# Gated attention in a four-layer program: a new order of work on TensorE, VectorE and ScalarE, and another lead-in

## The chip, the cores and the metric

The program runs on one core of one Trainium2 chip. The metric is the device time of one execution in microseconds (us), lower is better. The engines of a core have queues of their own and run side by side; they meet only at semaphores. Names as the profile has them: PE is TensorE (matmuls; PEld its weight loads), DVE is VectorE, ACT is ScalarE, POOL is GpSimd, SP issues the DMAs.

## What is computed

Four residual layers stand one after the other on x of 16 x 64 tokens by 256. Only the first is touched by the change:

```python
x = x + jnp.tanh(g_xattn[0]) * _L0_xattn_ref(_layernorm(x, axis=-1), ctx_2048, ...)   # this one
...
def _L0_xattn_ref(...):                     # s=64 tokens per batch, g=8 groups, 2 heads each, d=128
    ln_out = _ln(hidden_states, ln_w, ln_b)
    q = _fp8_linear_pertensor(ln_out, wq, wq_scale, q_in_scale)    # input rounded to fp8 first
    q = _ln(q, qln_w, qln_b)                                       # per head of 128
    k = _ln(_fp8_linear_pertensor(ln_out, wk, ...), kln_w, kln_b)
    v = _fp8_linear_pertensor(ln_out, wv, ...)
    core = _gqa(q, k, v)                                           # softmax attention
    qx = _ln(_fp8_linear_pertensor(ln_out, wqx, ...), qxln_w, qxln_b)
    kx, vx = jnp.split(jnp.einsum('bsi,oi->bso', cond, w_kv_x), 2, axis=-1)
    kx = _ln(kx, kxln_w, kxln_b)
    xout = _gqa(qx, kx, vx)                                        # attention over the context
    catq = _div_clamp_fp8(jnp.concatenate([core, xout]), proj_smooth)
    return jnp.einsum('bsi,oi->bso', catq, wproj) * (proj_in_scale * proj_w_scale)
```

The input of q, k, v and qx is the same row divided by four different scales ("kinds") and rounded to fp8 four times over. q, k and v are the own kinds, qx is the cross kind.

## The kernel before, in words

`gated_attention` keeps all 1024 tokens in SBUF. A **lead-in** makes LayerNorm rows, turns them on PE in four quarters of 256 tokens (into PSUM banks 4 to 7), applies the affine part (ACT, `lnT`), divides by the scale of each kind (ACT, `scaled16`, function `scale_rows(q)`), and rounds to fp8 (`quantise_rows(j)`, DVE, five instructions of `round_to_fp8`, lines 97 to 101, 128x2048 each: two chunks, four kinds, 256 tokens) into `xq`.

Then come 16 **half-steps** h = 0 to 15. Two of them form a group g = h // 2 with one set of weights: even g are the self-attention products (q, k, v), odd g the cross products (qx, and keys and values from the context). A half-step handles 512 tokens as four tiles i = 0 to 3:

- PE `project(h, i)` (line 242): the products of a tile into two PSUM banks, 0 and 1 for even i, 2 and 3 for odd i.
- ACT `squares` (line 418) sums squares per head, `copy_values` (426) takes the values out; POOL `rstd_of` makes the reciprocal deviation, an add (570) and a power (574).
- DVE `normalise(h, i)` (664 and 668): two multiplies, 128x512 of the first bank and 128x256 of the second, into `qn`.
- PE `turn_tile` (251, 254) turns `qn`; DVE `queries` (676, even i) and ACT `keys` (433, 437) take it out. Only then may `project` write these banks again.
- the unit u of 512 tokens by two query heads then goes through attention in two rounds r = 0, 1: PE `scores` (271), DVE `shift` (684, 690), ACT `exponent` (456), DVE `totals` (695, 697), POOL `normalise_probs` (579), PE `turn_probs` (281), ACT `probs_out` (463), PE `values` (301), ACT `take` (451), DVE `quantise(u, r)` (97 to 101, 128x1024), PE `outputs(u)` (315, 32 matmuls), DVE `add_outputs` (721).

In half-step h, the tiles of h stand between round 0 and 1 of unit h-1, and the end of unit h-2. Each engine has a function `step(h)` that writes this order out by hand; a semaphore makes each instruction wait for what it reads. DVE also prepares the next group's weights: in even half-steps `sum_weights` (632) and `centre_weights` (638), in odd ones `weights_low` (647, 649) and `output_weights_low` (655); ACT makes their high parts with `weights_high` (397) and `output_weights_high` (405). The layer ends with a tail; the next layer starts behind it.

## Time and profile before

| | us |
|---|---|
| median of 3 runs | 946.86 (945.33 to 949.88) |
| the profiled execution | 948.82 |
| its span, first to last instruction | 947.0 |
| lead-in and half-steps 0 and 1, to the first `normalise` of half-step 2 | 0 to 81.5 |
| half-steps 2 to 14 | 81.5 to 389.0 |
| half-step 15 and tail | 389.0 to about 431 |
| the three other layers | 431 to 947 |

Over the whole span PE is busy 89%, DVE 75%, ACT 57% and POOL 33%. These are averages over layers with different limits: in the layer that is changed DVE is the busiest engine. Its half-steps repeat, so one even and one odd half-step, read instruction by instruction, stand for the rest. "Half-step 8" below runs from 223.98 to 247.49 us and half-step 9 from 247.49 to 271.26, each from its first `normalise` to that of the next; the distance between two is called the period.

### The profile page before, as it was taken

What the parts mean: (1) busy time and instruction counts of PE and PEld (TensorE: products, weight loads), DVE (VectorE), ACT (ScalarE), POOL (GpSimd) and SP (SyncE); (2) the same over time, 40 slices, a digit from 0 to 9 for tenths busy, and PEclk for the clock granted to TensorE, in tenths of its full rate; (3) what the DMA queues carried; (4) which work ended last, traced back from release to release, by engine and by line L of the source; (5) the groups of instructions that cost most, each with busy time, mean ns of one, the idle gap of its engine ahead of it and who ended that gap; (6) DMA issues with size and microseconds to landing.
All of it is one profiled execution on the core that took longest, in us unless ns stands there. A gap on an engine that the chain in (4) does not pass through costs nothing. (4 is left out here: it accounts for less than half of the span.)

```text
span 947.0 us, 16909 instructions
## 1 busy us (share of the span) xinstructions
PE 839.7 (89%) x6150; PEld 674.0 (71%) x6152; DVE 713.9 (75%) x1135; ACT 539.0 (57%) x1579; POOL 312.9 (33%) x458
## 2 busy tenths in 40 slices
PE   1578988998899889976999999998999997999997
PEld 1567888777777787864778888885655554888886
DVE  7789899999999999798475555556698887466643
ACT  5667777777777777642543333322377775333332
POOL 1233334343434343323333333201233544042320
PEclk9989999999999999989999999999799998999999
DMA  4101010101010100006223333221000002101001
GB/s 159 45 2 67 2 67 2 68 1 68 2 67 2 67 2 24 1 2 229 81 73 119 116 116 116 67 66 65 3 2 1 2 1 68 34 33 49 18 0 45
DMA packets 13706, 46.26 MB, mean 49 GB/s; under 512 B 1952, under 2 KB 5376, under 8 KB 11328
## 3 DMA queue, kind: packets, MB, share of 16 engines
q1 hardware_dynamic: 13488, 45.27, 14.0%
q8 instruction: 43, 0.70, 0.3%
q14 instruction: 31, 0.25, 0.1%
q10 hardware_dynamic: 144, 0.03, 0.0%
HBM read 44.12 MB, written 1.18 MB: 48 GB/s over the span
## 5 line engine op out<-in xcount | busy, mean ns | idle before, releaser
L418 ACT ACTIVATE square<-ps 128x128 bf16<-128x128 f32 x384 | 100.7, 295 | 16.4 <-PE ps L242 16.2
L242 PE MATMUL ps<-wt_hi,xq 128*128 128x512 f32 (+1 forms) x256 | 88.2, 362 | 13.7 <-DVE wt_lo L649 12.4
L1335 POOL TENSOR_TENSOR moe_w_lo<-moe_w_all,moe_w_hi 128x384 fp32r<-128x384 f32 x48 | 56.5, 1211 | 122.5 <-ACT moe_w_hi L1438 122.5
L574 POOL TENSOR_TENSOR rstd<-rstd,half_neg 128x6 f32<-128x6 f32 x64 | 92.8, 1450 | 5.0
L1790 ACT ACTIVATE ca_probs<-ps 128x512 f32<-128x512 f32 x128 | 69.5, 595 | 31.0 <-PE ps L1706 30.0
L418 ACT ACTIVATION_READ_ACCUMULATOR square<-ps 128x1 f32 x384 | 85.9, 227 | 0.0
L242 PE MATMUL ps<-wt_lo,xq 128*128 128x512 f32 (+1 forms) x256 | 84.1, 349 | 0.0
L579 POOL TENSOR_TENSOR probs<-probs,total 128x512 f32<-128x512 f32 x32 | 37.7, 1179 | 139.0 <-DVE total L697 139.0
L1454 ACT CAST moe_in_hi<-moe_inner 128x512 fp32r<-128x512 f32 x48 | 29.8, 621 | 93.5 <-DVE moe_inner L1518 93.5
L1875 DVE TENSOR_REDUCE context_mx<-ps 128x4 f32<-128x1024 f32 x64 | 76.0, 1211 | 6.8 <-PE ps L1680 6.5
L1372 PE MATMUL ps<-moe_hT_hi,moe_w_hi 128*128 128x512 f32 x192 | 76.1, 396 | 5.0 <-POOL moe_w_lo L1335 4.4
L251 PE MATMUL ps<-ident,qn 128*128 128x128 f32 x256 | 42.8, 292 | 39.9 <-DVE qn L668 39.9
L1372 PE MATMUL ps<-moe_hT_hi,moe_w_lo 128*128 128x512 f32 x192 | 75.7, 394 | 0.0
L1372 PE MATMUL ps<-moe_hT_lo,moe_w_hi 128*128 128x512 f32 x192 | 75.5, 393 | 0.0
L1508 DVE TENSOR_TENSOR moe_act_g<-moe_act_g,ps 128x512 f32<-128x512 f32 x48 | 33.0, 688 | 54.7 <-PE ps L1372 54.6
L437 ACT ACTIVATE kT<-ps,vec 128x256 f32<-128x256 f32 x64 | 35.8, 560 | 63.8 <-PE ps L254 63.8
L242 PEld LDWEIGHTS ps<-wt_hi,xq 128*128 128x128 f32 x256 | 50.9, 199 | 21.6 <-DVE wt_lo L649 13.4
L315 PE MATMUL ps<-wp_hi,catq 128*128 128x256 f32 x240 | 61.4, 295 | 4.7 <-DVE catq L101 4.6
L1335 POOL TENSOR_TENSOR ffn_w_lo<-ffn_w_all,ffn_w_hi 128x384 fp32r<-128x384 f32 x28 | 34.5, 1260 | 84.7 <-ACT ffn_w_hi L1438 84.7
L664 DVE TENSOR_TENSOR qn<-ps,rstd 128x512 f32<-128x512 f32 x64 | 44.1, 688 | 22.9 <-POOL rstd L574 22.9
L251 PEld LDWEIGHTS ps<-ident,qn 128*128 128x128 f32 x256 | 29.4, 146 | 44.8 <-DVE qn L668 43.5
L315 PE MATMUL ps<-wp_lo,catq 128*128 128x256 f32 x240 | 59.9, 288 | 0.0
(230 smaller groups left out, 2455.8 us busy)
## 6 DMA issues: line engine op xcount, KB each, us to landing
moe_w_all<-in_experts SPq DMA_DIRECT2D x8, 1152.0 KB, 6.0
w_in<-in_wt SPq DMA_DIRECT2D x8, 1024.0 KB, 5.7
moe_shares<-route_rows SPq DMA_DIRECT2D x14, 384.0 KB, 3.7
wp_in<-in_wp SPq DMA_DIRECT2D x8, 512.0 KB, 3.5
moe_shares<-route_rows SPq DMA_DIRECT2D x14, 256.0 KB, 3.8
ffn_codes<-in_codes SPq DMA_DIRECT2D x8, 384.0 KB, 3.2
ffn_w_scales<-in_code_scales SPq DMA_DIRECT2D x8, 384.0 KB, 3.8
moe_shares<-route_rows SPq DMA_DIRECT2D x14, 128.0 KB, 3.2
```

The source lines that it names most:

```text
L242: last = mm(ps[:, first + bank, col:col + width], left[:, c, tokens], w[:, c, wcol:wcol + width], start=(j == 0), stop=(j == len(steps) - 1))
L251: last = nc.tensor.transpose(ps[:, bank, j * P:j * P + P], qn[:, i % 2, j, :], ident[:])
L315: last = mm(ps[:, out_bank(u) + j, q * HID:q * HID + HID], catq[:, f // HPG, f % HPG, t * P:t * P + P], w[:, f, :], start=(n == 0), stop=( ...
L418: last = nc.scalar.activation(square[:, i % 2, j, :], ps[:, bank, (j % 4) * P:(j % 4) * P + P], ACT.Square, scale=float(HD) ** -0.5, accum ...
L437: nc.scalar.activation(kT[:, :, t * P:t * P + P], ps[:, PROJ + 2 * (i % 2) + 1, 0:2 * P].rearrange("p (r n) -> p r n", r=2), ACT.Identity, ...
L574: nc.gpsimd.tensor_tensor(rstd[:, i % 2, :], rstd[:, i % 2, :], k.half_neg[:, 0:6], ALU.pow).then_inc(s["rstd_ready"], 1)
L579: nc.gpsimd.tensor_tensor(probs[:, r], probs[:, r], total[:, r, :].unsqueeze(2).broadcast_to([P, 8, SEQ]), ALU.mult).then_inc(s["probs_rea ...
L664: nc.vector.tensor_tensor(qn[:, i % 2, 0:4, :], ps[:, bank, :].rearrange("p (h d) -> p h d", h=4), rstd[:, i % 2, 0:4].unsqueeze(2).broadc ...
L1335: last = nc.gpsimd.tensor_tensor(w_lo[:, b, cols], w_all[:, b, cols], w_hi[:, b, cols].bitcast(F32), ALU.subtract)
L1372: last = mm(ps[:, bank, :], w[:, b, col:col + P], h[:, c, tokens], start=(n == 0), stop=(n == len(steps) - 1))
L1790: nc.scalar.activation(probs[:, head, :], ps[:, B_BANK + n % 3, :], ACT.Exp, scale=float(C_DIM) ** -0.5).then_inc(s["b_taken"], 1)
L1875: nc.vector.tensor_reduce(dst, ps[:, bank:bank + 2, :].rearrange("p e (q l) -> p e q l", q=CH), AX.X, ALU.max).then_inc(s["a_taken"], 1)
```

## The change

It has three parts.

**Another order in `step(h)`** of PE, ACT and DVE, for h from 1 on. PE: `outputs(h-2)` comes ahead of `turn_probs(h-1, 0)`. ACT: `weights_high(g+1, 1)` ahead of `keys(h, 1)`, `exponent(h-1, 1)` ahead of `probs_out(h-1, 0)`, and between the two `output_weights_high(g)` or `weights_high(g+1, 0)`; `probs_out(h-2, 1)` ahead of `copy_values(h, 1)`. DVE: `quantise(h-2, 1)` directly behind `totals(h-1, 0)`, the two halves of `weights_low` side by side, `normalise(h, 2)` and `(h, 3)` side by side and the two `add_outputs` behind them, `totals(h-1, 1)` ahead of `centre_weights(g+1, 1)` or `output_weights_low(g)`.

**One multiply in `normalise`** instead of two: 128x768 over both banks.

**The lead-in.** The kinds are numbered anew, so that the own ones are 0 to 2. `quantise_rows(0)` to `(3)` round the three own kinds of a quarter (128x1536); `quantise_rows(4)` rounds the cross kind of all tokens (128x2048) in half-step 1. `quantise_rows(2)` moves ahead of half-step 0. Half-step 0 has an order of its own, and its tiles 2 and 3 use banks 4 to 7. `acc` shares the memory of `h_rows`.

```diff
+        def bank_of(h, i):
+            return PROJ + 2 * (i % 2) + (4 if h == 0 and i >= 2 else 0)
...
             def project(h, i):
...
-                if n >= 2:
+                if h == 0 and i >= 2:
+                    pe.wait_ge(s["affine_done"], CH * 2 * (i - 1))
+                elif h == 1 and i < 2:
+                    pe.wait_ge(s["tk_copied"], i + 1)
...
+                if h == 0:
+                    project(h, 0)
+                    project(h, 1)
+                    project(h, 2)
+                    turn_tile(h, 0)
+                    project(h, 3)
+                    for i in range(1, 4):
+                        turn_tile(h, i)
+                    return
...
+                if is_unit(h - 2):
+                    outputs(h - 2)
                 if is_unit(h - 1):
                     turn_probs(h - 1, 0)
-                if is_unit(h - 2):
-                    outputs(h - 2)
...
                 if j > 0:
                     dve.wait_ge(s["quantised"], j)
-                round_to_fp8(nc, chain, scaled16[:, j % 2], power16[:], xq[:, :, :, ...])
+                if j < 4:
+                    dve.wait_ge(s["scaled"], 8 * j + 2 * OWN)
+                    round_to_fp8(nc, chain, scaled16[:, j % 2, :, 0:OWN], power16[:, :, 0:OWN], ...)
+                else:
+                    dve.wait_ge(s["scaled"], 32)
+                    round_to_fp8(nc, chain, scaled_cross[:], power16[:]..., xq[:, OWN])
...
             def normalise(h, i):
...
-                nc.vector.tensor_tensor(qn[:, i % 2, 0:4, :], ps[:, bank, :]...,
-                                        rstd[:, i % 2, 0:4]..., ALU.mult)
                 dve.wait_ge(s["v_copied"], n + 1)
-                nc.vector.tensor_tensor(qn[:, i % 2, 4:6, :], ps[:, bank + 1, 0:256]...,
-                                        rstd[:, i % 2, 4:6]..., ALU.mult
+                both = ps[:, bank:bank + 2, :].rearrange("p b (h d) -> p (b h) d", d=HD)
+                nc.vector.tensor_tensor(qn[:, i % 2], both[:, 0:6], rstd[:, i % 2]..., ALU.mult
                                         ).then_inc(s["normed"], 1)
...
+                if h == 0:
+                    normalise(h, 0)
+                    normalise(h, 1)
+                    queries(h, 0)
+                    normalise(h, 2)
+                    quantise_rows(3)
+                    normalise(h, 3)
+                    queries(h, 2)
+                    for c in range(CH):
+                        sum_weights(1, c)
+                        centre_weights(1, c)
+                    ...                          # ctx_lo, as before
+                    return
...
-                if h == 0:
-                    quantise_rows(2)
+                if h == 1:
+                    quantise_rows(4)
+                if is_unit(h - 2):
+                    quantise(h - 2, 1)
                 if ahead and h % 2 == 0:
                     sum_weights(g + 1, 0)
-                    centre_weights(g + 1, 0)
...
-                if is_unit(h - 2):
-                    quantise(h - 2, 1)
                 if is_unit(h - 1):
                     shift(h - 1, 1)
+                if ahead and h % 2 == 0:
+                    centre_weights(g + 1, 0)
```

What this makes of the queues, at three places. First VectorE in an even half-step, from `totals(h-1, 0)` (the first two rows) on. Before:

```order
L695 TENSOR_REDUCE total<-probs 128x8
L697 RECIPROCAL total<-total 128x8
L632 TENSOR_REDUCE w_mean<-w_in 128x6
L638 SCALAR_TENSOR_TENSOR w_in<-w_mean,w_in 128x768
L97 TENSOR_SCALAR scaled<-scaled 128x1024
L98 TENSOR_SCALAR power<-scaled 128x1024
L99 TENSOR_SCALAR power<-power 128x1024
L100 TENSOR_TENSOR scaled<-scaled,power 128x1024
L101 TENSOR_TENSOR catq<-scaled,power 128x1024
L684 TENSOR_REDUCE mx<-ps 128x8
```

Now:

```order
L740 TENSOR_REDUCE total<-probs 128x8
L742 RECIPROCAL total<-total 128x8
L97 TENSOR_SCALAR scaled<-scaled 128x1024
L98 TENSOR_SCALAR power<-scaled 128x1024
L99 TENSOR_SCALAR power<-power 128x1024
L100 TENSOR_TENSOR scaled<-scaled,power 128x1024
L101 TENSOR_TENSOR catq<-scaled,power 128x1024
L679 TENSOR_REDUCE w_mean<-w_in 128x6
L729 TENSOR_REDUCE mx<-ps 128x8
L735 TENSOR_TENSOR probs<-ps,mx 128x512
L685 SCALAR_TENSOR_TENSOR w_in<-w_mean,w_in 128x768
```

The rounding (97 to 101) that PE's `outputs` waits for moved ahead of the weight sum and the centring.

Second TensorE in the middle of a half-step, behind the last product of `project(h, 3)`. The difference, around the 32 matmuls of `outputs` (their first and their last row stand):

```order
 L242 MATMUL ps<-wt_hi,ctx_lo 128x512
-L281 MATMUL ps<-ident,probs 128x128 x4
 L315 MATMUL ps<-wp_hi,catq 128x256
...
 L315 MATMUL ps<-wp_lo,catq 128x256
+L281 MATMUL ps<-ident,probs 128x128 x4
 L251 MATMUL ps<-ident,qn 128x128 x4
```

The four turns of the probabilities went from ahead of `outputs` to behind it.

Third VectorE in the lead-in, now, from the third quarter's rounding on to the start of the weight sums of group 1:

```order
L97 TENSOR_SCALAR scaled<-scaled 128x2x768
L98 TENSOR_SCALAR power<-scaled 128x2x768
L99 TENSOR_SCALAR power<-power 128x2x768
L100 TENSOR_TENSOR scaled<-scaled,power 128x2x768
L101 TENSOR_TENSOR xq<-scaled,power 128x2x3x256
L714 TENSOR_TENSOR qn<-ps,rstd 128x768 x2
L721 TENSOR_SCALAR qT<-ps,vec 128x4x2x64
L714 TENSOR_TENSOR qn<-ps,rstd 128x768
```

The third quarter is now rounded ahead of the first `normalise`; the fourth stands behind these rows, between `normalise(0, 2)` and `normalise(0, 3)`.

## Rows read from the trace of the kernel before

**Rows 1.** Busy time by stretch: us, engines' busy us (instructions), PE clock, DMA share, GB/s
```profile
25.20:81.50 56.30, 39.96 (x284) 34.08 (x284) 45.79 (x59) 39.41 (x171) 18.27 (x21) 0.88 0.12 44
81.50:389.00 307.50, 277.23 (x2648) 243.67 (x2648) 281.25 (x451) 230.98 (x946) 125.44 (x130) 0.98 0.08 30
```

**Rows 2.** DVE groups, 81.5 to 389: busy us, mean ns, idle before and releaser
```profile
L664 DVE TENSOR_TENSOR qn<-ps,rstd 128x512 f32<-128x512 f32 x52 | 35.8, 688 | 12.0 <-POOL rstd L574 12.0
...
L98 DVE TENSOR_SCALAR power<-scaled 128x1024 uint16<-128x1024 uint16 x26 | 20.5, 789 | 0.9
...
L99 DVE TENSOR_SCALAR power<-power 128x1024 bf16<-128x1024 bf16 x26 | 11.1, 427 | 0.9
```

**Rows 3.** DVE in time, half-step 8: start us, duration us, instruction, idle before
```profile
223.98 0.68 DVE L664 TENSOR_TENSOR qn<-ps,rstd 128x512 f32<-128x512 f32 x1
224.58 0.41 DVE L668 TENSOR_TENSOR qn<-ps,rstd 128x256 f32<-128x256 f32 x1
224.91 0.68 DVE L684 TENSOR_REDUCE mx<-ps 128x8 f32<-128x512 f32 x1
...
228.71 0.90 DVE L632 TENSOR_REDUCE w_mean<-w_in 128x6 f32<-128x768 f32 x1
...
230.65 0.41 DVE L97 TENSOR_SCALAR scaled<-scaled 128x1024 bf16<-128x1024 bf16 x1
...
233.89 0.68 DVE L684 TENSOR_REDUCE mx<-ps 128x8 f32<-128x512 f32 x1
...
247.49 0.69 DVE L664 TENSOR_TENSOR qn<-ps,rstd 128x512 f32<-128x512 f32 x1 [1.21 <-POOL rstd L574]
```

**Rows 4.** POOL in time, half-step 8, same columns
```profile
228.87 1.04 POOL L579 TENSOR_TENSOR probs<-probs,total 128x512 f32<-128x512 f32 x1 [3.36 <-DVE total L697]
...
235.72 1.32 POOL L574 TENSOR_TENSOR rstd<-rstd,half_neg 128x6 f32<-128x6 f32 x1
242.34 1.20 POOL L579 TENSOR_TENSOR probs<-probs,total 128x512 f32<-128x512 f32 x1 [5.30 <-DVE total L697]
244.37 0.70 POOL L570 TENSOR_TENSOR rstd<-sumsq,eps 128x6 f32<-128x6 f32 x1 [0.83 <-ACT square L418]
245.15 2.30 POOL L574 TENSOR_TENSOR rstd<-rstd,half_neg 128x6 f32<-128x6 f32 x1
```

**Rows 5.** PE in time, from half-step 8 to the start of half-step 10, same columns
```profile
232.48 0.60 PE L281 MATMUL ps<-ident,probs 128*128 128x128 f32 x4
234.03 0.38 PE L315 MATMUL ps<-wp_hi,catq 128*128 128x256 f32 x1 [0.95 <-DVE catq L101]
...
237.96 0.60 PE L251 MATMUL ps<-ident,qn 128*128 128x128 f32 x4
...
239.36 1.16 PE L301 MATMUL ps<-pT,v_rows 64*128 64x128 f32 x16
240.45 0.50 PE L242 MATMUL ps<-wt_hi,xq 128*128 128x512 f32 x1
...
264.52 0.50 PE L242 MATMUL ps<-wt_hi,xq 128*128 128x512 f32 x1 [0.36 <-DVE wt_lo L647]
```

**Rows 6.** ACT in time, half-step 8, same columns
```profile
227.10 1.57 ACT L451 ACTIVATE scaled<-ps,r_smooth 128x256 bf16<-128x256 f32 x4
```

**Rows 7.** DVE in time, half-step 9, same columns
```profile
252.84 1.53 DVE L647 TENSOR_TENSOR wt_lo<-w_in,wt_hi 128x512 fp32r<-128x512 f32 x1
...
265.31 1.22 DVE L655 TENSOR_TENSOR wp_lo<-wp_in,wp_hi 128x1024 fp32r<-128x1024 f32 x1 [0.84 <-ACT wp_hi L405]
```

**Rows 8.** DVE in time, half-steps 0 to 2, same columns
```profile
35.97 0.69 DVE L97 TENSOR_SCALAR scaled<-scaled 128x2048 bf16<-128x2048 bf16 x1
...
41.62 0.94 DVE L632 TENSOR_REDUCE w_mean<-w_in 128x6 f32<-128x768 f32 x1
...
58.60 0.69 DVE L664 TENSOR_TENSOR qn<-ps,rstd 128x512 f32<-128x512 f32 x1
...
81.51 0.68 DVE L664 TENSOR_TENSOR qn<-ps,rstd 128x512 f32<-128x512 f32 x1
```

More of the change, by code:

```diff
@@ L150, in gated_attention @@
         catq = sb("catq", [P, 2, HPG, 512], F32R)
-        acc = sb("acc", [P, TILES, HID], F32)
+        acc = h_rows
         out_scale = sb("out_scale", [P, 1], F32)
@@ L219, in project @@
                 n, par = 4 * h + i, h // 2 % 2
[L220 removed]
+                first, tokens = bank_of(h, i), slice((4 * (h % 2) + i) * P, (4 * (h % 2) + i) * P + P)
                 if i == 0 and h % 2 == 0:
@@ L466, in step @@
                 g, here = h // 2, is_unit(h)
+                if h == 0:
+                    affine_rows(3)
+                    squares(h, 0)
+                    copy_values(h, 0)
+                    squares(h, 1)
+                    copy_values(h, 1)
+                    scale_rows(3)
+                    keys(h, 0)
+                    squares(h, 2)
+                    copy_values(h, 2)
+                    keys(h, 1)
+                    squares(h, 3)
+                    copy_values(h, 3)
+                    keys(h, 2)
+                    keys(h, 3)
+                    weights_high(1, 0)
+                    act.wait_ge(s["c_in"], 16)
+                    for c in range(CH):
+                        nc.scalar.copy(ctx_hi[:, c, :], ctx_in[:, c, :]).then_inc(s["c_high"], 1)
+                    return
                 if here:
@@ L479, in step @@
                     take(h - 2, 1)
+                if h % 2 == 1 and g + 1 < GROUPS:
+                    weights_high(g + 1, 1)
                 if here:
                     keys(h, 1)
-                if h % 2 == 1 and g + 1 < GROUPS:
-                    weights_high(g + 1, 1)
-                if h % 2 == 0 and h > 0 and g + 1 < GROUPS:
-                    weights_high(g + 1, 0)
-                if h == 0:
-                    scale_rows(3)
                 if here:
@@ L494, in step @@
                 if is_unit(h - 1):
+                    exponent(h - 1, 1)
+                if h % 2 == 1 and g < GROUPS:
+                    output_weights_high(g)
+                if h % 2 == 0 and h > 0 and g + 1 < GROUPS:
+                    weights_high(g + 1, 0)
+                if is_unit(h - 1):
                     probs_out(h - 1, 0)
-                    exponent(h - 1, 1)
                 if here:
@@ L499, in step @@
                     keys(h, 3)
-                if h == 0:
-                    weights_high(1, 0)
-                if h == 0:
-                    act.wait_ge(s["c_in"], 16)
-                    for c in range(CH):
-                        nc.scalar.copy(ctx_hi[:, c, :], ctx_in[:, c, :]).then_inc(s["c_high"], 1)
-                if h % 2 == 1 and g < GROUPS:
-                    output_weights_high(g)
                 if is_unit(h - 1):
@@ L547, in _ @@
                 weights_high(0, c)
-            scale_rows(1)
-            scale_rows(2)
+            for q in (1, 2):
+                affine_rows(q)
+                scale_rows(q)
             for h in range(UNITS):
@@ L788, in step @@
                     queries(h, 2)
-                if ahead and h % 2 == 1:
-                    weights_low(g + 1, 1)
                 if ahead and h % 2 == 0:
                     sum_weights(g + 1, 1)
+                if is_unit(h - 1) and h < LAST:
+                    totals(h - 1, 1)
+                if ahead and h % 2 == 0:
                     centre_weights(g + 1, 1)
@@ L795, in step @@
                     output_weights_low(g)
-                if is_unit(h - 1) and h < LAST:
-                    totals(h - 1, 1)
-                if h == 0:
-                    quantise_rows(3)
-                    for c in range(CH):
-                        dve.wait_ge(s["c_high"], c + 1)
-                        nc.vector.tensor_tensor(ctx_lo[:, c, :], ctx_in[:, c, :], ctx_hi[:, c, :].bitcast(F32), ALU.subtract
-                                                ).then_inc(s["c_low"], 1)
                 if is_unit(h - 1) and h < LAST:
```

78 lines of the change are left out of this document (47 added, 31 removed).

## The prediction

> **What bounds the kernel now.** I read the busy times by stretch first, to see which engine is full where the change is; then VectorE's groups, for what it waits for; then half-steps 8 and 9 instruction by instruction. Between 81.5 and 389 us DVE is busy 281.25 of 307.50 us and PE 277.23 [rows 1]. The stretch holds 13 half-steps (2 to 14), so the period is 307.5/13 = 23.65 us, of which DVE works 21.6 and idles 2.0. 12.0 us of the 26 us of idle time stand ahead of `normalise`, released by POOL's power [rows 2]. So the reader sees two loops of nearly one length. One is DVE's own queue. The other goes `normalise`, `quantise(h-2, 1)`, PE `outputs`, turns, `values`, `project` of the next half-step, squares, power, `normalise`. Both must be shorter for a gain.
>
> In half-step 8 PE starts `outputs` at 234.03 after 0.95 us of waiting for the rounding on DVE, and `project` of half-step 9 at 240.45, 16.47 after the half-step's start [rows 5]. POOL's add follows 3.92 later, its power ends at 247.45, and DVE starts at 247.49 after idling 1.21 [rows 3, 4].
>
> POOL and DVE hold each other up here. `normalise_probs` takes 1.04 beside DVE's weight sum, which itself takes 0.90 as usual. The one at 242.34 takes 1.20 and DVE's line 98 averages 0.789 over 26 where line 99, the same size, averages 0.427; the trace has it at either 0.43 or 1.15, so half of them lose about 0.7 [rows 2 to 4]. Line 647 took 1.53 over such a POOL instruction in half-step 9 [rows 7]. The power at 245.15 took 2.30 against 1.32 at 235.72 [rows 4], under the rounding's long last instructions.
>
> **The change part by part.** I count from the first `normalise` of a half-step, N = 0, in us.
>
> *One multiply for two.* The pair takes 0.60 + 0.33 from start to start [rows 3]. 256 columns more on the first cost 0.27, the second less its fixed 0.06. So one instruction of 768 is 0.87: 0.06 saved, four times a half-step, 0.25. The waits gain nothing, since the values are copied long before the power ends.
>
> *Even half-step.* DVE: `normalise` 0.87, `shift` 1.3, `normalise` 0.87, `queries` 0.7, `totals` 0.83 end at 4.6. Now `quantise(h-2, 1)` follows, which takes 233.89 - 230.65 = 3.24 undisturbed [rows 3]. Its input, ACT's `take`, was ready at 228.67, 4.69 after the start [rows 3, 6], so it waits about 0.1. And POOL's `normalise_probs(h-1, 0)`, which lay beside the weight sum, now falls on it: +0.7. It ends at 8.7, against 9.9 before. PE's `outputs` is free to start at about 8.8 in self groups, where `project(h, 3)` ends at 8.5 (232.48 [rows 5]), and at 9.5 in cross groups, where it ends at 9.4; before it started at 10.05. 3.9 of `outputs`, 0.55 `turn_probs`, 1.3 turns of two tiles, 1.1 `values`: the next `project` starts at 15.75 or 16.45, where it was 16.47 [rows 5]. DVE goes on: sum 0.95, shift 1.3, centring 0.95, two `normalise` 1.75, two adds 1.25, `queries` 0.7, sum 0.95, `totals` 0.85, centring 0.9, rounding 3.24 + 0.7 = 22.2. The two short waits for POOL between its third and fourth `normalise` go, since both powers are done by then.
>
> *Odd half-step.* The same start; rounding ends at 8.7; it was already disturbed on line 647, so the collision is only moved. Both halves of `weights_low` 2.45, `shift` 1.3, two `normalise`, adds and `queries` 3.7, `totals` 0.85, `output_weights_low` 1.15, rounding 3.95: 22.3. The 0.84 of waiting for the high part [rows 7] goes, as ACT makes it before, not behind, the keys. The price lies on PE: `weights_high` (1.25) now stands ahead of `keys(h, 1)`, and with it `project(h, 3)`, `outputs` starts at 9.4 and the next `project` at 16.4; before, 17.0 (264.52 [rows 5]).
>
> *Both loops together.* From `project` to the next `normalise` the shortest way is 3.92 + 0.20 + 0.1 + 1.32 + 0.1 = 5.65 [rows 4], 0.4 more for a cross group's wider products, and up to 1.2 more where the power meets the end of the rounding, as at 245.15. Even self: 15.75 + 5.65, under DVE's 22.2: 22.3. Even cross: the powers come late, 22.9. Odd self, followed by cross products: 16.4 + 6.05 + 0.75 = 23.2. Odd cross: 22.6. Mean 22.75, against 23.65: 0.9 by 13 half-steps is **11.7 us**. DVE alone as the bound, 22.25, would give 18; the full contention on every power, 23.4, would give 3.
>
> *Lead-in and half-steps 0 and 1.* A rounding of 128x2048 takes 41.62 - 35.97 = 5.65 [rows 8], one of 1024 3.24, so one of 1536 about 4.45 (mean of the two). Four of these and one of 5.65 are 23.45 against 4 x 5.65 = 22.6: work is moved, not removed. The first `project` comes 1.2 to 1.4 earlier. `normalise(0, 0)` then waits for two roundings and lands at 32.8, was 32.5. Free banks let PE project tiles 2 and 3 early, but ACT squares tile 2 only behind its scaling, to about 37, so DVE idles some 3.5 ahead of `normalise(0, 2)`. By this count the next half-step starts at about 55.4, was 58.60, and its extra rounding of 5.65 takes that back: half-step 2 at 80.7, was 81.51 [rows 8]. **0.8 us**, with 3 either way, since PE is idle longer and its clock is the least certain here (granted 0.88 in this stretch [rows 1]).
>
> *Half-step 15 and tail.* No weights are prepared, and in ACT the turned probabilities and keys stand behind the last output weights: `scores(15, 0)` comes about 0.3 later. **-0.3**. The other layers keep their order. The later use of `h_rows` as `acc` and its zeroing, now behind the turned rows at about 14.5, has until half-step 2: nothing.
>
> Sum: 11.7 + 0.8 - 0.3 = 12.2 us. On the profiled execution's 948.8 that gives 936.6; the median of the runs lies 1.96 below that execution, so 934.7.
>
> The Trainium skill (SBUF — State Buffer, Who interferes with whom) says that a VectorE instruction in a two-port mode, or with two SBUF inputs, and a GpSimd instruction that reads SBUF exclude each other for a whole instruction, and that a reduction never contends. The trace agrees: 1.04 and 0.90 side by side, 0.43 stretched by 0.7. It speaks against moving the rounding under `normalise_probs` in even half-steps: by it the sum is as above, without it 0.7 x 6 = 4 us larger.
>
> **The rivals.**
>
> *DVE is all that counts* (more gain). If the powers start in the gaps between the rounding's instructions, the period is 22.25 and the lead-in gives its 1 to 3: 18 + 2, about 928. For: DVE is busy 281.25 of 307.50 [rows 1]. Against: the 12.0 us ahead of `normalise` [rows 2].
>
> *The gain is given back by contention* (same). Moved earlier, the rounding meets POOL twice a half-step and the power once more: period 23.4, 3 us; 944. For: 245.15 [rows 4]. Against: half-step 9 bears such a collision already, on line 647 [rows 7], and is only 0.26 longer than half-step 8.
>
> *Slower.* ACT becomes the late one: in odd half-steps the keys of tile 1 wait behind the weights, and `output_weights_high` waits for all of `outputs` (it overwrites what `outputs` reads), with `probs_out(h-1, 0)` queued behind it and PE's `values` behind that. I count the two chains from the end of `outputs` as equal: ACT 1.05 + 0.65 + 0.2, PE 0.55 + 1.3. If the end of `outputs` reaches ACT late, or `outputs` starts 1.3 later than counted, each odd half-step loses over 1 us against before, in place of gaining 0.6 in `project`'s start, and with half-step 1 filled by 5.65 more rounding the sum is 7 x 1.0 lost and 3 from the lead-in: about 957. It decides from 1.3 us on.
>
> *The reordering does nothing*, as PE's loop keeps 23.65 through another wait: 946.
>
> **How the numbers follow.** Forecast (gain 5 to 17) 0.62: 934.7. More gain 0.14: 928. Contention or nothing 0.17: 944 to 946. Slower 0.07: 957. Leaving out the slower case and parts of the outer ones gives 927 to 945. Half a per cent (4.7 us, about what a measurement can tell) is 942.1 and 951.6: faster 0.77, same 0.17, slower 0.06.
>
> **What would show it.** Right: the distance between first `normalise` instructions falls to 22.2 to 23.3; idle ahead of `normalise` falls from 12.0; `outputs` starts 8.8 to 9.6 after the half-step; line 98 averages near 1.1, since both roundings are hit; no wait ahead of `output_weights_low`. Half-step 2 starts at 78 to 84, and from there the other layers shift as a block. Wrong: a new wait of over 0.5 us ahead of `values` or `keys`, a period over 23.5, or another layer changing its length.

## The result and the profile after

The changed kernel took 942.83 us (median of 15 runs, 941.3 to 946.4) against 947.26 for the kernel before, measured beside it: a ratio of 0.9962, 95% interval 0.9948 to 0.9976. It is faster, by 2.3 to 4.9 us. 934.7 was forecast, in a range of 927 to 945, with 12.2 us of gain: the direction held and the median lies in the range, but the gain is a third of what was forecast.

Busy time of the changed kernel by stretch. Its first three stretches are the lead-in with half-steps 0 and 1, half-steps 2 to 14, and half-step 15 with the tail; the fourth is the three other layers. The second line answers to the second of [rows 1], the columns are the same (us, busy us and instructions of PE, PEld, DVE, ACT, POOL, PE clock, DMA share, GB/s):

```profile
22.30:81.11 58.81, 40.65 (x284) 35.30 (x284) 46.43 (x57) 41.55 (x176) 22.55 (x20) 0.79 0.13 46
81.11:385.50 304.39, 276.08 (x2648) 241.39 (x2648) 277.07 (x398) 234.57 (x948) 133.53 (x130) 0.99 0.08 29
385.50:427.50 42.00, 32.33 (x332) 28.92 (x332) 37.69 (x58) 21.10 (x65) 12.73 (x15) 0.96 0.01 1
427.50:940.80 513.30, 482.32 (x2870) 360.77 (x2872) 328.57 (x519) 232.01 (x367) 151.28 (x283) 0.98 0.19 60
```

Half-steps 2 to 14 take 304.4 us where they took 307.5. DVE works 4.2 us less and idles 1.1 us more. Half-step 2 begins at 81.11, was 81.51; the last half-step with its tail is as long as before (42.0). The rest of the span's difference, 2.7 us, lies in the three layers that nobody touched: 513.2 us here, 515.9 in the profile of before, and between 511.1 and 516.6 in the profiles of the first experiments. So a span compares badly here, and I read the attention layer's half-steps.

The groups of DVE in that stretch, to be held against [rows 2]:

```profile
L714 DVE TENSOR_TENSOR qn<-ps,rstd 128x768 f32<-128x768 f32 x52 | 48.8, 951 | 17.8 <-POOL rstd L616 17.8
...
L98 DVE TENSOR_SCALAR power<-scaled 128x1024 uint16<-128x1024 uint16 x26 | 19.8, 760 | 0.9
L97 DVE TENSOR_SCALAR scaled<-scaled 128x1024 bf16<-128x1024 bf16 x26 | 18.8, 723 | 4.3 <-ACT scaled L473 4.3
...
L99 DVE TENSOR_SCALAR power<-power 128x1024 bf16<-128x1024 bf16 x26 | 11.1, 427 | 0.9
```

The wait ahead of `normalise`, which was to go, grew from 12.0 to 17.8 us. Where it comes from shows at one place, the end of half-step 6. POOL first, then DVE (start us, duration us, instruction, idle before):

```profile
195.62 0.52 POOL L612 TENSOR_TENSOR rstd<-sumsq,eps 128x6 f32<-128x6 f32 x1 [1.48 <-ACT square L440]
196.21 2.31 POOL L616 TENSOR_TENSOR rstd<-rstd,half_neg 128x6 f32<-128x6 f32 x1
```

```profile
196.11 1.22 DVE L101 TENSOR_TENSOR catq<-scaled,power 128x1024 fp32r<-128x1024 bf16 x1
...
198.55 0.96 DVE L714 TENSOR_TENSOR qn<-ps,rstd 128x768 f32<-128x768 f32 x1 [1.22 <-POOL rstd L616]
```

The power starts 0.1 us after DVE began line 101. It takes 2.31 us where one alone takes 1.32: the 1.12 us that are left of line 101's row, and 1.18 more. DVE, now done, idles 1.22 us for it. All powers of the changed kernel that start so, six in this stretch, take 2.30 or 2.31. [Rows 3, 4] show the same picture at 245.15 in the kernel before. While the two meet, a half-step is DVE's queue plus about 1.2 us, and a PE that is a little earlier or later changes nothing.

The section on the chip says that the engines meet only at semaphores. Here they also meet without one, as in the rows above: no semaphore holds the power until line 101 is done.

And a wait that the prediction had not named, in half-step 9 (PE, then DVE):

```profile
261.05 1.16 PE L314 MATMUL ps<-pT,v_rows 64*128 64x128 f32 x16 [0.41 <-DVE h_rows L766]
...
262.14 0.50 PE L255 MATMUL ps<-wt_hi,xq 128*128 128x512 f32 x1
```

```profile
259.63 1.27 DVE L766 TENSOR_TENSOR h_rows<-h_rows,ps 128x512 f32<-128x512 f32 x2
```

`values(h-1, 0)` writes the banks that `outputs(h-2)` filled, so it waits until `add_outputs` has read them, and the adds now stand behind both `normalise`. The list of waits has 11 of them in the stretch, of up to 0.4 us each, 4.1 us in all:

```profile
PE ps L314 <- DVE h_rows L766: 4.1, 11, 0.4
```

### The profile page after: what moved, and what is told of

Same layout as the page of the kernel before. It is cut to its first block and busy times, and to the rows that moved or that the text cites. A ratio compares the mean times of both kernels' runs of the same rounds, so it can differ in the third digit from the quotient of the medians.

```text
span 940.8 us, 16853 instructions
## 1 busy us (share of the span) xinstructions
PE 834.9 (89%) x6150; PEld 669.7 (71%) x6152; DVE 707.2 (75%) x1076; ACT 542.3 (58%) x1579; POOL 324.7 (35%) x458
## 3 DMA queue, kind: packets, MB, share of 16 engines
HBM read 44.12 MB, written 1.18 MB: 48 GB/s over the span
## 5 line engine op out<-in xcount | busy, mean ns | idle before, releaser
L616 POOL TENSOR_TENSOR rstd<-rstd,half_neg 128x6 f32<-128x6 f32 x64 | 96.3, 1504 | 5.0
L621 POOL TENSOR_TENSOR probs<-probs,total 128x512 f32<-128x512 f32 x32 | 45.9, 1435 | 119.6 <-DVE total L742 119.6
L440 ACT ACTIVATION_READ_ACCUMULATOR square<-ps 128x1 f32 x384 | 83.6, 218 | 0.0
L714 DVE TENSOR_TENSOR qn<-ps,rstd 128x768 f32<-128x768 f32 x64 | 60.1, 951 | 28.0 <-POOL rstd L616 28.0
L612 POOL TENSOR_TENSOR rstd<-sumsq,eps 128x6 f32<-128x6 f32 x64 | 23.3, 364 | 105.7 <-ACT square L440 105.7
L328 PE MATMUL ps<-wp_hi,catq 128*128 128x256 f32 x240 | 59.0, 286 | 0.3 <-DVE catq L101 0.3
L1578 DVE TENSOR_TENSOR moe_in_lo<-moe_inner,moe_in_hi 128x512 fp32r<-128x512 f32 x48 | 33.9, 706 | 33.1 <-ACT moe_in_hi L1509 33.1
```

What stands on the lines that cost most here:

```text
L328: last = mm(ps[:, out_bank(u) + j, q * HID:q * HID + HID], catq[:, f // HPG, f % HPG, t * P:t * P + P], w[:, f, :], start=(n == 0), stop=( ...
L440: last = nc.scalar.activation(square[:, i % 2, j, :], ps[:, bank, (j % 4) * P:(j % 4) * P + P], ACT.Square, scale=float(HD) ** -0.5, accum ...
L616: nc.gpsimd.tensor_tensor(rstd[:, i % 2, :], rstd[:, i % 2, :], k.half_neg[:, 0:6], ALU.pow).then_inc(s["rstd_ready"], 1)
L621: nc.gpsimd.tensor_tensor(probs[:, r], probs[:, r], total[:, r, :].unsqueeze(2).broadcast_to([P, 8, SEQ]), ALU.mult).then_inc(s["probs_rea ...
L714: nc.vector.tensor_tensor(qn[:, i % 2], both[:, 0:6], rstd[:, i % 2].unsqueeze(2).broadcast_to([P, 6, HD]), ALU.mult).then_inc(s["normed"], 1)
```

## The experiments

Each kernel's own comparison with the kernel before is the ratio; the last column is read from its profile, from the first `normalise` of half-step 2 to that of half-step 15 (307.5 in the kernel before). Ratios are to be compared and not medians, since the kernel before, run again beside each group, had a median of 947.54 (x), 947.06 (y), 947.14 (w) and 944.77 (v). The recorded expectations speak of theories: Q, VectorE's own queue sets the length of a half-step; L, a loop through PE sets it; P, POOL's power, held up by the rounding, sets it. A single one of these 13 half-steps is now and then about 1 us longer than its likes, before and after alike, so differences under 1.5 us in this column say little.

| kernel | median us | ratio, 95% interval | half-steps 2 to 14, us |
|---|---|---|---|
| changed kernel | 942.83 | 0.9962 (0.9948 to 0.9976) | 304.4 |
| x1 multiply alone | 944.22 | 0.996 (0.9945 to 0.9976) | 304.3 |
| x2 lead-in alone | 946.67 | 0.9987 (0.9962 to 1.0012) | 307.0 |
| x3 order alone | 951.92 | 1.003 (1.0001 to 1.006) | 307.7 |
| x4 low weights late | 943.01 | 0.9955 (0.9929 to 0.9981) | 304.0 |
| y1 changed, split | 937.09 | 0.9882 (0.9837 to 0.9928) | 300.4 |
| y2 changed, no add | 928.45 | 0.9804 (0.975 to 0.9859) | 293.7 |
| y3 changed, small multiply | 938.58 | 0.9913 (0.9882 to 0.9945) | 301.3 |
| y4 changed, adds early | 948.83 | 1.0023 (0.9997 to 1.005) | 313.0 |
| w1 before, split | 942.63 | 0.9959 (0.9943 to 0.9974) | 305.4 |
| w2 before, no add | 936.71 | 0.989 (0.9865 to 0.9915) | 299.0 |
| w3 changed, split, no add | 926.11 | 0.9789 (0.9757 to 0.9821) | 292.6 |
| w4 changed, split, add on ACT | 933.84 | 0.9864 (0.9818 to 0.991) | 295.3 |
| v1 multiply alone, no add | 936.21 | 0.9905 (0.9869 to 0.9942) | 297.6 |
| v2 order alone, no add | 932.5 | 0.9873 (0.9837 to 0.9909) | 295.9 |

### The parts of the change, one at a time

**x1, the multiply alone.** The kernel before with this edit in `normalise`:

```diff
-                nc.vector.tensor_tensor(qn[:, i % 2, 0:4, :], ps[:, bank, :]..., rstd[:, i % 2, 0:4]..., ALU.mult)
-                nc.vector.tensor_tensor(qn[:, i % 2, 4:6, :], ps[:, bank + 1, 0:256]..., ALU.mult).then_inc(...)
+                both = ps[:, bank:bank + 2, :].rearrange("p b (h d) -> p (b h) d", d=HD)
+                nc.vector.tensor_tensor(qn[:, i % 2], both[:, 0:6], rstd[:, i % 2]..., ALU.mult).then_inc(...)
```

> The kernel before with the one change that normalise multiplies 128x768 at once. Theory Q (VectorE's own queue sets the period of a half-step): 0.06 us saved 64 times, so 3 to 4 us faster than before. Theory L (a loop through PE sets it: project, squares, POOL's power, normalise, and back over the adds and values to the next project): normalise itself ends only 0.04 earlier, so 0 to 1.5 us faster, and the idle time of VectorE ahead of normalise grows by what is saved.

Its ratio, 0.996, is that of the whole change, and its half-steps 2 to 14 are as short. The total is what theory Q forecast. The wait ahead of `normalise`, which by theory L should have grown by what was saved, 3.2 us, is 13.0 us against 12.0:

```profile
L667 DVE TENSOR_TENSOR qn<-ps,rstd 128x768 f32<-128x768 f32 x52 | 49.6, 955 | 13.0 <-POOL rstd L574 12.9
```

Half-step by half-step the picture is less clean. DVE works 0.24 us less in each, and three of the four kinds are about 0.14 shorter (table under x3). Even half-steps of self groups are 0.8 shorter in two of three cases, since the power there now starts ahead of line 101 and not under it; and one half-step of the kernel before was one of the long ones. So part of x1's 3.2 us is a shift of phase that nobody had counted. Three other pairs of kernels that differ in the multiply have half-steps shorter by 0.11 (v1 and w2), 0.17 (y2 and v2, which differ in the lead-in too) and 0.19 (changed kernel and x3, likewise).

**x2, the lead-in alone.** The new lead-in and half-step 0, the old order from half-step 1 on, two multiplies.

> The new lead-in and half-step 0, with the old order from half-step 1 on and the two multiplies of before. Both theories: half-step 2 begins within 1 us of 81.5 (the profile of the changed kernel has 81.11), the total within 1.5 us of before. If the lead-in's free banks were worth something that the new order of half-step 1 took back, half-step 2 would begin at 79 or earlier.

No measurable difference. Its half-step 2 began at 83.52, later than either expectation. PE's clock in half-step 1 can differ that much: in x1, whose lead-in is that of before, half-step 2 began at 85.19 and not at 81.51. Between 75 and 80 us the profile of before and that of x1 read:

```profile
75.00:80.00 5.00, 5.00 (x31) 3.93 (x31) 4.26 (x7) 4.53 (x23) 2.18 (x3) 1.00 0.42 144
```

```profile
75.00:80.00 5.00, 5.00 (x27) 3.94 (x26) 3.11 (x6) 3.63 (x7) 0.14 (x1) 0.57 0.02 5
```

The third number from the end is the clock: 1.00 (2.4 GHz) in the one, 0.57 in the other, that is near its lower level of 1.2 GHz for most of the stretch. PE had waited for DVE in both, up to 2.5 and 2.3 us at a time. v1, the other kernel with the old lead-in and one multiply, began half-step 2 at 84.17, with a clock of 0.62 in this stretch, so the multiply may have a part in it; that isn't shown. A lead-in's worth of under 3 us can't be read from one profile, and x2's interval (3.5 us less to 1.1 us more) is all that is known.

**x3, the order alone.** PE, ACT and DVE in the new order from half-step 1 on, the old lead-in, two multiplies.

> The new order of PE, ACT and DVE from half-step 1 on, with the old lead-in and the two multiplies. My recorded sum would have 8 to 9 us from it. Theory L: the order makes outputs start earlier, but the adds now stand behind both normalise and gate values, and the power meets the rounding: within 1.5 us of before, with half-steps of self groups at even h about 1 us shorter and those of cross groups not shorter.

This was the term from which 8 to 9 us were forecast. Alone it is no faster, rather slower (ratio 1.003), though its half-steps 2 to 14 are as long as before; the rest of the ratio lies outside them. The distances from one first `normalise` to the next, in us, for the four kinds of half-step (typical value; h mod 4):

| | 0: even, self | 1: odd, self | 2: even, cross | 3: odd, cross |
|---|---|---|---|---|
| forecast | 22.3 | 23.2 | 22.9 | 22.6 |
| before | 23.5 | 23.8 | 23.6 | 23.9 |
| changed | 22.0 | 23.7 | 24.0 | 23.8 |
| x3, order alone | 22.2 | 23.9 | 24.1 | 24.05 |
| x1, multiply alone | 22.7 | 23.65 | 23.4 | 23.75 |

The even half-steps of self groups gained a little more than forecast; the odd ones gained nothing, and the even ones of cross groups lost 0.4.

**x4, less DVE work ahead of the adds in odd half-steps.**

```diff
                 if ahead and h % 2 == 1:
                     weights_low(g + 1, 0)
-                    weights_low(g + 1, 1)
...
                 if here:
                     queries(h, 2)
+                if ahead and h % 2 == 1:
+                    weights_low(g + 1, 1)
```

> The changed kernel, with the second half of weights_low put back behind queries(h, 2), so that in odd half-steps 1.2 us less of DVE work stands ahead of the two adds. Theory L: values, and with it the next project, start 0.4 to 0.7 us earlier after the half-step's first normalise (16.74 and 17.12 in the changed kernel), over 6 or 7 odd half-steps 2 to 4 us faster than the changed kernel, near 939. Theory Q: the same work in another order on VectorE, no change, near 943; and slower if PE then waits for the low weights.

No change, as theory Q had it, but not for that reason alone: the adds' wait went from the odd half-steps (0.41 us to 0.12), and another took its place. PE now waits for the low weights ahead of the next half-step's first product, here in half-step 5:

```profile
167.86 0.50 PE L255 MATMUL ps<-wt_hi,xq 128*128 128x512 f32 x1 [0.73 <-DVE wt_lo L694]
```

So x4 doesn't tell what the adds' wait is worth.

### The power under the rounding

**y1, the last rounding instruction in two halves**, in the changed kernel, so that POOL can get in between:

```diff
-    chain(nc.vector.tensor_tensor(out, y, e, ALU.subtract))
+    nc.vector.tensor_tensor(out[:, 0], y[:, 0], e[:, 0], ALU.subtract)
+    chain(nc.vector.tensor_tensor(out[:, 1], y[:, 1], e[:, 1], ALU.subtract))
```

> The changed kernel with the last instruction of each rounding (line 101, 128x1024, 1.22 us) split into two of 128x512, so that POOL can start between them. Theory P (POOL's power, held up by DVE's long rounding instructions, sets the next normalise): the power at the start of even half-steps of self groups, 2.30 us in the changed kernel, takes 1.7 or less, the wait ahead of normalise falls by 0.4 to 0.6 in half-steps where it is 1.2 now, 2 to 5 us faster than the changed kernel. Theory Q (VectorE's queue): 0.06 us added 32 times, up to 2 us slower.

An instruction more on the busiest engine, and the kernel is faster: 0.9882 against 0.9962 for the changed kernel. The same place as above, the end of half-step 6, POOL and DVE of y1:

```profile
193.82 0.52 POOL L612 TENSOR_TENSOR rstd<-sumsq,eps 128x6 f32<-128x6 f32 x1 [1.47 <-ACT square L440]
194.41 1.77 POOL L616 TENSOR_TENSOR rstd<-rstd,half_neg 128x6 f32<-128x6 f32 x1
```

```profile
194.31 0.69 DVE L765 TENSOR_TENSOR catq<-scaled,power 128x512 fp32r<-128x512 bf16 x1
194.92 0.69 DVE L766 TENSOR_TENSOR catq<-scaled,power 128x512 fp32r<-128x512 bf16 x1
...
196.22 0.96 DVE L714 TENSOR_TENSOR qn<-ps,rstd 128x768 f32<-128x768 f32 x1 [0.61 <-POOL rstd L616]
```

The power waits for one half, takes 1.77 where it took 2.31, and DVE idles 0.61 where it idled 1.22. Theory P expected 1.7 or less, and 0.4 to 0.6 off the wait. The sum of the waits ahead of `normalise` in the stretch is 12.3 us, was 17.8, and half-steps 2 to 14 are 4.0 us shorter. The rest of the 7.6 us between the two ratios lies where the profile of one run can't show it; the two intervals taken together allow 3 us as well.

**y2, no add of epsilon.** In the changed kernel, POOL's power reads the sum of squares directly. The epsilon of the head norms is left out, and ACT, which waited for the add before it wrote the sums again, waits for the power:

```diff
-    nc.gpsimd.tensor_tensor(rstd[:, i % 2, :], sumsq[:, i % 2, :], k.eps[:, 0:6], ALU.add).then_inc(s["rstd_step"], 1)
-    pool.wait_ge(s["rstd_step"], n + 1)
-    nc.gpsimd.tensor_tensor(rstd[:, i % 2, :], rstd[:, i % 2, :], k.half_neg[:, 0:6], ALU.pow)...
+    nc.gpsimd.tensor_tensor(rstd[:, i % 2, :], sumsq[:, i % 2, :], k.half_neg[:, 0:6], ALU.pow)...
```

> The changed kernel, which leaves out the add of epsilon on POOL ahead of the power in the head norms (64 instructions of 0.2 us and their meetings with DVE). Theory P: from project to the next normalise 0.3 to 1.0 us less in each half-step, 4 to 9 us faster than the changed kernel, until VectorE's queue bounds at a period of about 22.2 to 22.6. Theory Q: no change.

Ratio 0.9804: some 14 us less than the changed kernel, more than the upper end of what theory P expected. The end of half-step 6 again, POOL and DVE:

```profile
190.81 1.64 POOL L612 TENSOR_TENSOR rstd<-sumsq,half_neg 128x6 f32<-128x6 f32 x1 [1.47 <-ACT square L440]
```

```profile
191.30 1.22 DVE L101 TENSOR_TENSOR catq<-scaled,power 128x1024 fp32r<-128x1024 bf16 x1
192.49 0.96 DVE L710 TENSOR_TENSOR qn<-ps,rstd 128x768 f32<-128x768 f32 x1
```

From the squares to the root 1.64 us pass, where the add, the gap and the power took 2.90. Only 0.27 of the difference is the add itself, undisturbed, with its gap; the rest is meetings avoided, as the power now starts before line 101 and not 0.1 us after its start. DVE doesn't wait here at all. At the end of odd half-steps of self groups it still does, 1.22 us: there the power takes the add's place under line 101.

**y3, the probabilities' multiply made small.** In the changed kernel, POOL's `normalise_probs` multiplies 8 columns in place of 512. The rest of the normalisation of the probabilities is left out.

> The changed kernel, which leaves out most of POOL's multiply of the probabilities (8 columns in place of 512, so 0.1 us in place of 1.2 to 1.9). If the meetings of this multiply with the rounding are the price that kept the new order from paying, every rounding runs undisturbed (lines 97 and 98 at 0.43) and the period falls by 1.2 to 1.5 us, 16 to 20 us faster than the changed kernel. If the loop over the power and the adds sets it, it falls by under 0.7, since most of what DVE saves becomes idle time ahead of normalise: 4 to 9 us faster.

Ratio 0.9913, half-steps 2 to 14 301.3, 3.1 less: 0.24 a half-step. Of the 1.2 to 1.5 us that the meetings of this instruction with both roundings cost, hardly anything comes out. This is what the expectation had for a loop through power and adds as the bound. DVE works 15.4 us less in the stretch (261.7 against 277.1), but its waits ahead of `normalise` grow from 17.8 to 27.0:

```profile
L714 DVE TENSOR_TENSOR qn<-ps,rstd 128x768 f32<-128x768 f32 x52 | 49.5, 953 | 27.0 <-POOL rstd L616 23.1 <-ACT v_rows L448 3.6
```

So x1 doesn't stand for every saving on DVE: the way through PE and POOL is nearly as long as DVE's queue, and a saving of 1.2 us a half-step runs into it. Moving the rounding under it was no loss worth the 4 us that the prediction laid to it.

**y4, the adds early.** In the changed kernel, both weight sums and the centring, and the second half of `weights_low`, stand behind the adds; ACT makes the even half-step's high weights in the odd one:

```diff
+                if ahead and h % 2 == 1:
+                    weights_low(g + 1, 1)
                 if here:
                     queries(h, 2)
                 if ahead and h % 2 == 0:
+                    sum_weights(g + 1, 0)
+                    centre_weights(g + 1, 0)
                     sum_weights(g + 1, 1)
...
+                if h % 2 == 1 and h > 1 and g + 1 < GROUPS:
+                    weights_high(g + 1, 0)
                 if here:
                     keys(h, 0)
```

> The changed kernel with less DVE work ahead of the two adds: the weight sum and centring of even half-steps and the second half of weights_low stand behind the adds, and ACT makes the high part of the even half-step's weights in the odd one, ahead of its keys. Theory A (the adds gate values): the next project starts 16.1 or earlier after the half-step's first normalise in cross groups, 16.65 and 17.12 now, and the total is 3 to 6 us faster than the changed kernel if the power does not take it back; with the power's wait as the second bound, the earlier project meets the rounding and the gain is 0 to 2 us.

The next project does start earlier in even half-steps, 16.3 after the first `normalise` in cross groups (16.65) and 15.65 in self groups (15.95). But the total is 6 us longer, and half-steps 2 to 14 8.6. In even half-steps the way from there to the next `normalise` grew by more than was won, to 7.64 and 7.92, with the sum and the centring now in it. In the odd ones ACT's keys come late behind the moved high weights, PE's products of tile 3 wait for them, and DVE idles for the power of these, here in half-step 7:

```profile
217.14 0.96 DVE L715 TENSOR_TENSOR qn<-ps,rstd 128x768 f32<-128x768 f32 x1 [1.56 <-POOL rstd L617]
```

So the adds' wait is real, but what it costs isn't settled: both tries to take it away brought another wait.

### Is it the new order that the power held back?

**w1**, the kernel before with the split of y1 and nothing else, and **w2**, the kernel before without the add of epsilon (which it leaves out, as y2).

> The kernel before with the last rounding instruction (line 101) split in two, nothing else. Theory P (POOL's power, held up by the rounding's long last instruction, sets the next normalise, in the old order too): the wait ahead of normalise in the odd half-steps falls by about 0.6, 3 to 8 us faster than before. If the split pays only in the new order, within 2 us of before; in that case the new order is worth about 6 us once the power is free.

> The kernel before, which leaves out POOL's add of epsilon ahead of the power. With the new order this was worth about 14 us against the changed kernel. If the new order pays only when the power is quick, this gives 8 us or less against before; if both orders are bound by the same loop, it gives 12 to 15 here too, and the order itself is worth no more than 3.

w1 gives 0.9959, w2 0.989, which lies between w2's two expectations. The old order gains 4 and 10 us from these edits, the changed kernel 7.6 and 15. So the change as a whole is worth about 0.4% with the slow power, 0.8% with the split and 0.9% without the add.

**v1 and v2**, the multiply alone and the order alone, both leaving out the add of epsilon.

> The kernel before with the merged multiply alone, which leaves out POOL's add of epsilon. Before without the add is 936.7, the changed kernel without it 928.45. If the one multiply is the whole worth of the change here too, this gives 928 to 930; if the order pays once the power is quick, 933 to 935.

> The new order alone, with the old lead-in and two multiplies, which leaves out POOL's add of epsilon. With the add the order alone was 0 to 6 us slower than before. If what it gained was taken back where the power meets the rounding, it is now 3 to 6 us faster than before without the add (936.7): 931 to 934. If the order is worth nothing in itself, 936 to 939.

With the power quick the multiply alone adds nothing that can be measured (0.9905 against 0.989 without it; half-steps 1.4 us shorter); it meets neither of its two expectations. The order alone gives 932.5, which lies in the 931 to 934 expected for an order held back by the power, but the kernel before was quicker too beside it (944.77). By the ratios, 0.9873 against w2's 0.989, the order is worth 1.6 us, less than the 3 to 6 expected, and the two intervals overlap. The half-steps say it more clearly: 299.0 with neither, 295.9 with the order, 293.7 with the whole change, where with the add they were 307.5, 307.7 and 304.4. The order is worth 3 us in this stretch once the power is quick, and nothing before. That is still a third of the forecast.

**w3**, the changed kernel with the split, which also leaves out the add of epsilon.

> The changed kernel with the split, which leaves out the add of epsilon. If the power is still held up by the rounding in some half-steps (cross groups, 6.7 from project to normalise in the run without the add), those fall to 6.2 and the period to 22.3: 3 to 5 us faster than without the add alone. If VectorE's queue and the adds' gate bound now, no change or 2 us slower.

926.11, ratio 0.9789: the half-steps are 1.1 us shorter than without the add alone, less than expected. Of the wait ahead of `normalise` only 7.6 us were left in y2; the split takes 2.5 of them, and the extra instruction costs 1.4 of DVE's time.

**w4**, the changed kernel with the split, and the add of epsilon on ScalarE, from where POOL's power takes the sum:

```diff
                 last.then_inc(s["sq_done"], 1)
+                act.wait_ge(s["sq_done"], n + 1)
+                nc.scalar.activation(sumsq[:, i % 2, :], sumsq[:, i % 2, :], ACT.Identity, bias=k.eps[:, 0:1])...
```

> The changed kernel with the split, and the add of epsilon moved from POOL to ScalarE (one activation of 128x6 behind the squares), so that the kernel computes all it has to and POOL meets the rounding once and not twice ahead of a normalise. ScalarE pays some 0.3 us for each of 64 on the same chain, POOL saves 0.27 and one meeting. Theory P: from project to normalise 0 to 0.5 us less than with the split alone, total 931 to 938. If ScalarE's own chain is lengthened by more than that, slower than the split alone by up to 5.

933.84, ratio 0.9864. This kernel computes all that the kernel before does and is faster than it and than the changed one; against the split alone its interval leaves it open (0.9818 to 0.991 and 0.9837 to 0.9928), but its half-steps are 5.1 us shorter. At the end of half-step 6 the power is no longer held up:

```profile
192.00 0.30 ACT L444 ACTIVATE sumsq<-sumsq,eps 128x6 f32<-128x6 f32 x1
```

```profile
192.38 1.32 POOL L614 TENSOR_TENSOR rstd<-sumsq,half_neg 128x6 f32<-128x6 f32 x1 [1.81 <-ACT sumsq L444]
```

```profile
191.81 0.69 DVE L762 TENSOR_TENSOR scaled<-scaled,power 128x1024 bf16<-128x1024 bf16 x1
192.54 0.69 DVE L763 TENSOR_TENSOR catq<-scaled,power 128x512 fp32r<-128x512 bf16 x1
193.15 0.69 DVE L764 TENSOR_TENSOR catq<-scaled,power 128x512 fp32r<-128x512 bf16 x1
193.75 0.95 DVE L712 TENSOR_TENSOR qn<-ps,rstd 128x768 f32<-128x768 f32 x1
```

The add lies beside a DVE instruction that it doesn't meet, and the power starts 0.1 us before line 762's row ends and takes its bare 1.32 us. The two halves of the last rounding instruction start while it runs, and neither is longer for it (0.69).

## Why the prediction was half right

**Two loops, and DVE's queue alone doesn't bound: right.** So was the picture of POOL's power held up by the rounding; it was read from 245.15 [rows 4] before the result. The four periods that it gave did not follow alike: 22.9 and 22.6, for the cross groups, stand there without a sum, the instructions listed for odd half-steps add up to 22.1 and not 22.3, and the outer case of 928 is 927 by its own 20 us of gain. Of its own signs of being wrong one came true: a period over 23.5, in three of the four kinds.

**The step that failed is "Both loops together".** It priced the power's meeting with the rounding once in four half-steps, and gave `values` no wait for the adds. It added two times: from the first `normalise` to the next `project`, and from there to the next `normalise`. Measured on the changed kernel, us, by kind of half-step (h mod 4):

| | 0 | 1 | 2 | 3 |
|---|---|---|---|---|
| normalise to next project, forecast | 15.75 | 16.4 | 16.45 | 16.4 |
| measured | 15.95 | 16.75 | 16.65 | 17.13 |
| from there to the next normalise, forecast | 6.55 | 6.8 | 6.45 | 6.2 |
| measured | 6.05 | 6.99 | 7.31 | 6.71 |

The four misses of the first line add up to 1.48 us, those of the second to 1.06, together 2.5 us in four half-steps, or 8.3 us over 13, nearly the 8.6 between the 11.7 forecast and the 3.1 that came.

- *First line.* The prediction sent `values` straight behind the turned tiles. It had counted where the adds end in DVE's queue (14.9 and 15.45 after the first `normalise`, by its own sum), but not followed their semaphore to `values`. The row at 261.05 stands at 15.65. The reading needed was not a row but a line of the code, the wait for `out_added`. The largest miss, 0.73 in odd cross half-steps, is in part another one: the 17.0 of before was read in an odd self half-step, where the odd cross ones had 17.4. What the missed wait costs in all stays open (x4, y4).
- *Second line.* The forecast took the end of the power as 5.65 to 6.8 behind `project`, with the meeting of power and rounding charged in full (0.75 and more) in one of four half-steps. It happens in three of four: the power takes 2.3 us, or the add 1.19. In the kernel before it was two of four, and the reorder moved it to other ones. Starts in us behind the half-step's first `normalise`, in half-steps 8 to 11 before and 4 to 7 now:

| | 0 | 1 | 2 | 3 |
|---|---|---|---|---|
| before: line 101 | 21.07 | 22.60 | 21.12 | 22.74 |
| before: power | 21.17 | 21.97 | 21.22 | 21.65 |
| before: add | 20.39 | 21.41 | 20.87 | 21.29 |
| changed: line 101 | 20.81 | 21.02 | 21.52 | 21.40 |
| changed: power | 20.19 | 22.38 | 21.62 | 21.50 |
| changed: add | 19.88 | 21.13 | 21.03 | 21.05 |

In odd half-steps the rounding came 1.3 to 1.6 us earlier, but squares, add and power only 0.15 to 0.3. So POOL, which had started ahead of line 101, came to lie under it. In even self half-steps it was the other way round: the power gained 1.0, the rounding 0.3, and the meeting went, which is why this kind alone paid. In even cross half-steps both came 0.4 later. The end of half-step 9, before and now:

```profile
269.46 1.77 POOL L574 TENSOR_TENSOR rstd<-rstd,half_neg 128x6 f32<-128x6 f32 x1
270.08 1.23 DVE L101 TENSOR_TENSOR catq<-scaled,power 128x1024 fp32r<-128x1024 bf16 x1
```

```profile
266.42 1.23 DVE L101 TENSOR_TENSOR catq<-scaled,power 128x1024 fp32r<-128x1024 bf16 x1
266.51 1.19 POOL L612 TENSOR_TENSOR rstd<-sumsq,eps 128x6 f32<-128x6 f32 x1 [2.06 <-ACT square L440]
...
269.13 0.96 DVE L714 TENSOR_TENSOR qn<-ps,rstd 128x768 f32<-128x768 f32 x1 [1.49 <-POOL rstd L616]
```

A wait for another engine's long instruction is no fixed price: it is 0 to 1.2 us by the phase, and the reorder itself moved the phase. The two lines of the table therefore hang together: where `project` is late by more than a few tenths, as in odd cross half-steps, that alone can bring the power under line 101. That is an estimate from these rows; no run shows it.

**One multiply for two: right in size, and in part by luck.** 0.25 us a half-step was forecast. Alone it gave a ratio of 0.996, 2.3 to 5.2 us, as much as the whole change. But kernels that differ in it have half-steps of like kind 0.11 to 0.19 us shorter; the rest came in x1 where the power happened to slip ahead of line 101.

**Lead-in: 0.8 us forecast, 0.4 in the profile, not measurable alone.** `normalise(0, 0)` landed at 32.48, where 32.8 was counted, and half-step 1 began at 54.32, not 55.4; that one then took 1.5 us longer than counted. *Tail:* 0.3 us longer was forecast, 0.06 shorter was measured.

**The rounding under `normalise_probs`, at 0.7 us a half-step: the meetings are there** (lines 97 and 98 average 0.72 and 0.76, where 97 was 0.41 and 98 0.79 before; the sign named, 1.1 for line 98, did not come), but y3 shows that their price hardly reaches the end. What the trace showed was a longer instruction, and the prediction took that for a longer half-step.

**The rivals.** The second, "the gain is given back by contention" (3 us, 944, at 0.17 with the rival of no effect), comes near the number, and near the cause where it speaks of the power. Its other half, the rounding that meets POOL twice, cost little by y3, and it had no wait for the adds. It deserved more than the forecast, since [rows 2] had 12 us of this wait and [rows 4] its mechanism.

## What to carry to other kernels

When POOL makes a small value that VectorE waits for, look at what VectorE runs while POOL starts: a long instruction with two SBUF inputs cost its own rest here, and cutting it in two, or taking one of POOL's instructions off the chain, can be worth more than a new order of everything else: 4.0 us of the half-steps by y1, 3 by the order at its best. Before pricing a reorder, follow every semaphore of the instruction that was moved back, not only of the ones moved forward. And count where both sides of such a meeting land after the reorder; where a few tenths decide, price it by its worst case.

## What the runs showed of the hardware

- An extra instruction on the engine that is busy 91% of the time made the kernel faster: 128x1024 in 1.22 us against two of 128x512 at 0.69 each, which start 0.61 apart.
- A POOL instruction of 128x6 that starts under a DVE instruction of 1.22 us with two SBUF inputs takes 2.31 us, and under a half of it, 0.69 us, 1.77; one alone takes 1.32. In the changed kernel, y1, y2, w3 and w4 such a power that started under the last rounding instruction always took what was left of VectorE's row and 1.17 to 1.19 us more. The Trainium skill (SBUF — State Buffer, Who interferes with whom) says that the later of the two blocks until the first has finished; both numbers agree.
- The other way round it did not hold for this small instruction: VectorE's instructions with two SBUF inputs that started while a power was already running were not longer. The three in the changed kernel took 1.22 us, the twelve in y1 0.68 or 0.69. POOL's 128x512 multiply did stretch VectorE, from 0.43 to 1.15 us (line 98).
- The same small add took 0.19 us on POOL when undisturbed and 0.52 under the rounding; on ScalarE it took 0.30 in both instances beside the rows above.
